# Routing, roots and input statistics of two lanes kept in shared tiles

## The diff under test

The tiles of routing, roots and input statistics hold eight tiles (`LT`) instead of four for each lane, and each small operation on them is issued once. The maxima, replacements and statistics are still issued for each tile. In the loop the diagonal of both lanes now comes ahead of the statistics of both lanes, which before alternated with it. The store of the roots waits for both lanes. The table `probs` of 16 columns, with its copy from `probs_q`, is gone: `match_replace` reads the 32 transposed columns, whose 24 padding columns ScalarE makes zero by a bias of -10000 ahead of its sigmoid.

```diff
-        probs = lanes("probs", [P, TILES, 16])
-        probsT = lanes("probsT", [P, P])
-        probs_q = lanes("probs_q", [P, TILES, Q])
+        probsT = sb("probsT", [P, LANES, P])
+        probs = sb("probs", [P, LT, Q])
...
-                    drains(af(probsT[g][:], at("route", g)[:, 0:P], ACT.Sigmoid), g, "route")
+                    drains(af(probsT[:, g, :], at("route", g)[:, 0:P], ACT.Sigmoid, bias=WT["pad_bias"][:]), g, "route")
...
                 for g in both:
                     drained(dve, i, g, "route")
-                    last = nc.vector.transpose(probs_q[g][:].rearrange("p j q -> p (j q)"), probsT[g][:])
+                front_step(i, nc.vector.transpose(probs[:].rearrange("p t q -> p (t q)"),
+                                                  probsT[:].rearrange("p g n -> p (g n)")))
+                stand_alone(dve)
+                for t in range(LT):
+                    last = nc.vector.max(top[:, t, :], probs[:, t, 0:E])
                 front_step(i, last)
+                stt(den[:], top[:, :, 0], 1e-20, top[:, :, 1], ALU.add, ALU.add)
+                front_step(i, nc.vector.tensor_copy(pick[:, :, 0:2], top[:, :, 0:2]))
                 stand_alone(dve)
-                for g in both:
-                    nc.vector.tensor_copy(probs[g][:, :, 0:E], probs_q[g][:, :, 0:E])
-                    for j in range(TILES):
-                        last = nc.vector.max(top[g][:, j, :], probs_q[g][:, j, 0:E])
+                nc.vector.reciprocal(den[:], den[:])
+                for t in range(LT):
+                    last = nc.vector.match_replace(rest[:, t, :], pick[:, t, :], probs[:, t, :], 0.0)
                 front_step(i, last)
+                tt(share[:], top[:, :, 0:2], den[:].unsqueeze(2).to_broadcast([P, LT, 2]), ALU.mult
+                   ).then_inc(both_done["share"], 1)
...
             def front_root(i):
 
-                for g in both:
-                    ready(dve, i, g, "root2")
-                    last = tt(picked[g][:], picked[g][:],
-                              share[g][:].unsqueeze(3).to_broadcast([P, TILES, 2, E]), ALU.mult)
+                ready_both(dve, i, "root2")
+                front_step(i, tt(picked[:], picked[:], share[:].unsqueeze(3).to_broadcast([P, LT, 2, E]), ALU.mult))
...
+            def front_stats(i, gs, passed_on):
+
+                of = tiles_of(gs)
+                for g in gs:
+                    dve.wait_ge(x_loaded[g], 16 * i + 16)
+                moments(i, [x_in[g][:, j, :] for g in gs for j in range(TILES)], stats_x[:, of, :], mv_x[:, of, :],
+                        passed_on)
...
                 front_root(i + 1)
                 for g in both:
-                    if more:
-                        front_stats(i + 2, g)
                     front_diag(i + 1, g)
+                if more:
+                    front_stats(i + 2, both, front_step)
                 tail_kvm(i)
                 start_grow(i + 1)
...
+            def front_rstd(i, gs):
+
+                of = tiles_of(gs)
+                ready(pool, i, gs[0], "mv0")
+                tt(rs_x[:, :, of], ve_x[:, :, of], minus_half[:, :, of], ALU.pow).then_inc(done["rstd0"][gs[0]], 1)
...
             def front_root(i):
 
-                for g in both:
-                    ready(pool, i, g, "share")
-                    tt(share[g][:], share[g][:], plus_half[:], ALU.pow).then_inc(done["root2"][g], 1)
+                ready_both(pool, i, "share")
+                tt(share[:], share[:], plus_half[:], ALU.pow).then_inc(both_done["root2"], 1)
```

More of the change, by code:

```diff
@@ L43 @@
 TURNS = B * T // (LANES * G)
+LT = LANES * TILES
 NH, HS = 2, 64
@@ L65 @@
 EARLY = {"WxT": P, "Ww": P, "WvT0": P, "Wo": P, "ident": P, "Wk0": P, "Wr0": P, "routerT": Q,
-         "head_cols": Q, "ln_g": 1, "ln_b": 1, "bw": 1, "bq": 1, "mu_r": 1, "mu_k": 1}
+         "head_cols": Q, "ln_g": 1, "ln_b": 1, "bw": 1, "bq": 1, "pad_bias": 1, "mu_r": 1, "mu_k": 1}
 LATE = {"level_mask": LOW * BLK // 2, "diag_mask": BLK, "w2": E * P, "WqT": P, "WkvT": 2 * P, "fWrT": P,
@@ L69 @@
 ROWS = {"bkv": 2 * P, "gamma": P, "beta": P}
-BIAS_AT = (0, 0)
+BIAS_AT = 0
 NORM_AT = (1, 2)
@@ L139, in build @@
         rest_r, rest_k = sb("rest_r", [P, 1]), sb("rest_k", [P, 1])
-        minus_half = sb("minus_half", [P, 2, TILES])
-        plus_half = sb("plus_half", [P, TILES, 2])
+        minus_half = sb("minus_half", [P, 2, LT])
+        plus_half = sb("plus_half", [P, LT, 2])
         x_in = lanes("x_in", [P, TILES, P])
@@ L149, in build @@
         rs = lanes("rs", [P, TILES])
[L150 to L155, removed]
+        stats_x = sb("stats_x", [P, LT, 6])
+        mv_x = sb("mv_x", [P, LT, 2])
+        ve_x = sb("ve_x", [P, 2, LT])
+        inv_x = sb("inv_x", [P, LT])
+        rs_x = sb("rs_x", [P, 2, LT])
+        bias_x = sb("bias_x", [P, LT])
         bias_y = lanes("bias_y", [P, TILES])
@@ L170, in build @@
         w1 = vw[1][:].rearrange("p j n -> p (j n)")
-        probs = lanes("probs", [P, TILES, 16])
-        probsT = lanes("probsT", [P, P])
-        probs_q = lanes("probs_q", [P, TILES, Q])
+        probsT = sb("probsT", [P, LANES, P])
+        probs = sb("probs", [P, LT, Q])
         diag_q = lanes("diag_q", [P, TILES, Q])
[L175 to L183, removed]
+        top = sb("top", [P, LT, E])
+        pick = sb("pick", [P, LT, E])
+        rest = sb("rest", [P, LT, Q])
+        den = sb("den", [P, LT])
+        gap = sb("gap", [P, LT, E])
+        share = sb("share", [P, LT, 2])
+        picked = sb("picked", [P, LT, 2, E])
+        root = sb("root", [P, LANES, E, TILES])
+        rootT = sb("rootT", [P, LT * E])
         cw_rows = [nc.dram_tensor(f"cw_rows{g}", (E, G), F32, kind="Internal").ap() for g in range(LANES)]
@@ L242, in build @@
         dve_passed = sem("dve_passed")
-        names = ["act_sq", "bias0", "bias2", "centred", "expert_out", "gate1", "share", "root2", "rootT", "kF_level", "k_tok", "ksq",
+        names = ["act_sq", "bias0", "bias2", "centred", "expert_out", "gate1", "kF_level", "k_tok", "ksq",
                  "mv0", "mv1", "mv2", "out", "rd", "ysum", "rF0", "rF_level", "rk", "rstd0",
@@ L248, in build @@
         done = {n: sems(n + "_done") for n in names}
+        both_done = {n: sem(n + "_both_done") for n in ("share", "root2", "rootT")}
+        first_step = sem("first_step")
         block = ctx.enter_context(nc.Block())
@@ L283, in ready, with ready_both, tiles_of @@
             eng.wait_ge(done[name][g], i * per + k)
+        def ready_both(eng, i, name):
+            eng.wait_ge(both_done[name], i + 1)
+        def tiles_of(gs):
+            return slice(gs[0] * TILES, (gs[-1] + 1) * TILES)
         @block.sync
@@ L322, in front_rows @@
             def front_rows(i):
+                ready_both(sp, i, "rootT")
                 for g in range(LANES):
-                    ready(sp, i, g, "rootT")
                     for q in range(4):
@@ L328, in front_rows @@
                             cw_rows[g].rearrange("e (j q b) -> q (e j) b", j=TILES, q=4)[q],
-                            rootT[g][32 * q:32 * q + 32, :])
+                            rootT[32 * q:32 * q + 32, 32 * g:32 * g + 32])
                         last.then_inc(rows_stored[g], 16)
@@ L678, in front_norm @@
             def front_norm(i, g):
-                ready(act, i, g, "bias0")
+                ready(act, i, 0, "bias0")
                 for j in range(TILES):
-                    last = af(xn[g][:, j, :], x_in[g][:, j, :], ACT.Identity, scale=rs_x[g][:, 0, j:j + 1],
-                              bias=bias_x[g][:, j:j + 1])
+                    t = g * TILES + j
+                    last = af(xn[g][:, j, :], x_in[g][:, j, :], ACT.Identity, scale=rs_x[:, 0, t:t + 1],
+                              bias=bias_x[:, t:t + 1])
                 last.then_inc(done["xn"][g], 1)
@@ L686, in front_norm @@
                 for j in range(TILES):
-                    last = af(zn[g][:, j, :], xn[g][:, j, :], ACT.Copy, scale=rs_x[g][:, 1, j:j + 1])
+                    t = g * TILES + j
+                    last = af(zn[g][:, j, :], xn[g][:, j, :], ACT.Copy, scale=rs_x[:, 1, t:t + 1])
                 last.then_inc(done["zn"][g], 1)
@@ L829, in _ @@
                 tail_norm(TURNS - 1, g)
-        DVE_STEPS, DVE_FRONT_STEPS = LANES * 8, LANES * 5 + 8
+        DVE_STEPS, DVE_FRONT_STEPS = LANES * 8, 5 + 8
         @block.vector
@@ L846, in _, with moments @@
             front_step, front_steps = passing(dve, dve_front_step, DVE_FRONT_STEPS)
-            def moments(i, g, src, st, out, passed_on):
-                for j in range(TILES):
-                    last = nc.vector.bn_stats(st[g][:, j, :], src[:, j, :])
+            lane1_step, lane1_steps = passing(dve, first_step, 5)
+            def moments(i, srcs, st, out, passed_on):
+                for t, src in enumerate(srcs):
+                    last = nc.vector.bn_stats(st[:, t, :], src)
                 passed_on(i, last)
                 stand_alone(dve)
```

(95 more changed lines are left out.)

## The program it belongs to

```python
x = L0_attn_x                                   # (32, 256, 128) float32
xn = _layernorm(x)
s = _L0_attn_ref(xn, ...)     # layernorm again, decaying recurrence over 256 tokens, 2 heads of 64
g = _silu(_L0_ffn_ref(xn, ...))
x = x + s * g
xn = _layernorm(x)
s = _L1_attn_ref(xn, ...)     # linear attention, 16 heads of 8, layernorm
g = _silu(_L1_ffn_ref(xn, ...))                 # token shift, r * relu(k)^2
x = x + s * g

# in _L0_ffn_ref: two of eight experts for every token
router_probs = sigmoid(xf @ router_w.T)
top_w, sel = top_k(router_probs, 2)
top_w = top_w / (top_w.sum(-1, keepdims=True) + 1e-20)
y = square(relu(xf @ W1e)) @ W2e                # every expert
out = einsum('etd,te->td', y, cw)               # cw holds top_w at sel, else 0
```

## The kernel as it stood

| What | Before |
| --- | --- |
| time, median of 3 runs | 629.85 us (629.62 to 634.19) |
| profiled execution, its own time | 629.26 us |
| its span in the trace | 627.5 us |
| mean granted TensorE clock | 0.973 of full speed |
| TensorE matmul busy | 561.7 us (90%) |
| VectorE busy | 515.3 us (82%) |
| ScalarE busy | 398.1 us (63%) |
| GpSimd busy | 360.7 us (57%) |
| GpSimd power on 128x4, L1197 | x32, mean 1017 ns |
| GpSimd power on 128x8, L1238 | x16, mean 1770 ns |

### One profiled run, no edit

The page is one execution under the profiler, slowest core; times in us unless marked ns, Lnnn a source line. Parts: engine busy times, 40 slices in busy tenths (PEclk is TensorE's granted clock), DMA queues, the critical chain, the costliest instruction groups (busy, mean ns, idle before and its releaser), DMA issues. The chain is left out here.

```text
span 627.5 us, 17359 instructions
## 1 busy us (share of the span) xinstructions
PE 561.7 (90%) x6186; PEld 464.8 (74%) x6186; DVE 515.3 (82%) x1575; ACT 398.1 (63%) x830; POOL 360.7 (57%) x383
## 2 busy tenths in 40 slices
PE   4759999999979999999989999899999999899680
PEld 3448977788668977789667887789777986689470
DVE  6778389987999789987999879997999879687755
ACT  5617757566946769368755669378675769438252
POOL 4666147952696446953577525973569526764205
PEclk9969999999999999999999999999999999999795
DMA  7055013522145030631243120640325311540101
GB/s 249 3 169 137 1 34 83 148 46 69 34 146 127 1 101 12 184 79 31 71 136 107 31 79 23 160 113 13 89 62 163 51 34 34 150 125 1 33 2 33
DMA packets 47489, 49.69 MB, mean 79 GB/s; under 512 B 5952, under 2 KB 30528, under 8 KB 47296
## 3 DMA queue, kind: packets, MB, share of 16 engines
q1 hardware_dynamic: 47424, 48.74, 27.8%
HBM read 44.27 MB, written 4.46 MB: 78 GB/s over the span
## 5 line engine op out<-in xcount | busy, mean ns | idle before, releaser
L657 ACT ACTIVATE act_sq<-u 128x512 f32<-128x512 f32 x128 | 76.1, 624 | 107.9 <-DVE u L902 83.6
L466 PEld LDWEIGHTS bank_y<-late,act_sq 128*128 128x128 f32 x1024 | 124.3, 192 | 5.4
L1226 POOL TENSOR_TENSOR kF<-kF,tot 128x256 f32<-128x256 f32 x96 | 90.1, 958 | 63.6 <-PE bank_c L443 32.3
L466 PE MATMUL bank_y<-late,act_sq 128*128 128x128 f32 x1024 | 124.6, 275 | 0.0
L893 DVE TENSOR_TENSOR rF<-rF,tot 128x512 f32<-128x512 f32 x96 | 87.8, 948 | 15.3 <-PE bank_c L443 11.7
L902 DVE SCALAR_TENSOR_TENSOR u<-bank_h,cw_b 128x512 f32<-128x512 f32 x128 | 83.5, 682 | 17.8 <-PE bank_h L459 17.3
L457 PE MATMUL bank_h<-xnT_hi,w_hi 128*128 128x512 f32 x128 | 59.0, 461 | 5.6 <-DVE att L1073 4.2
L1197 POOL TENSOR_TENSOR rs<-ve,minus_half 128x4 f32<-128x4 f32 x32 | 32.5, 1017 | 54.8 <-DVE ve L861 52.1
L1298 POOL TENSOR_TENSOR o_out<-att,x 128x512 f32<-128x512 f32 x16 | 20.8, 1300 | 64.2 <-DVE att L1095 64.2
L458 PE MATMUL bank_h<-xnT_hi,w_lo 128*128 128x512 f32 x128 | 51.1, 399 | 0.0
L459 PE MATMUL bank_h<-xnT_lo,w_hi 128*128 128x512 f32 x128 | 51.1, 399 | 0.0
(11 more groups left out here) (162 smaller groups left out, 1411.4 us busy)
## 6 DMA issues: line engine op xcount, KB each, us to landing
cw_b<-cw_rows SPq DMA_DIRECT2D x128, 256.0 KB, 4.4
x_in<-x SPq DMA_DIRECT2D x16, 256.0 KB, 3.2
x_res<-x SPq DMA_DIRECT2D x16, 256.0 KB, 3.2
out<-o_out SPq DMA_DIRECT2D x16, 256.0 KB, 2.3
late<-in_late SPq DMA_DIRECT2D x1, 1024.0 KB, 8.0
cw_rows<-rootT SPq DMA_DIRECT2D x64, 4.0 KB, 1.4
vw<-in_w SPq DMA_DIRECT2D x1, 512.0 KB, 6.2
early<-in_early SPq DMA_DIRECT2D x1, 483.0 KB, 4.9
```

Source lines behind the costliest of these rows:

```text
L466: last = mm(at("moe", g)[:, j * P:(j + 1) * P], act_sq[g][:, j * P:(j + 1) * P], w2[:, e, :], start=(e == 0 and j == 0), stop=(e == E - 1) ...
L657: af(act_sq[g][:], u[g][:], ACT.Square).then_inc(done["act_sq"][g], 1)
L1226: tt(left, left, pairs(g, l)[:, :, 1:2].to_broadcast([P, G // (2 * half), half]), ALU.mult).then_inc(done["kF_level"][g], 1)
```

## On the chip

Run time went down by 1.5%.

| What | Kernel before | Changed kernel |
| --- | --- | --- |
| time, first comparison | 631.09 us (629.62 to 634.19, 4 runs) | 621.45 us (621.18 to 623.23, 4 runs) |
| ratio | | 0.9852, 95% interval 0.9816 to 0.9888 |
| span of the profiled execution | 627.5 us | 619.3 us |
| its own time | 629.26 us | 621.18 us |
| mean granted TensorE clock | 0.973 | 0.972 |

The account below looks back on a forecast made before the run. VectorE was taken to set the pace where the change acts, with GpSimd's power and kF holding the turn afterwards. About 1.0 us in each of seven turns plus 1.5 us in the opening made 8.5 us: 621.5 us, range 614 to 627.5.

Parts of the forecast that it names:

- Where the change acts: In a turn of about 74 us, VectorE, busy almost without a gap from 294.8 to 330.9 us, sets the pace.
- How much VectorE saves: In each turn, VectorE has about 3.8 us less to do, from routing, roots and statistics; most of it turns into waiting.
- Routing and roots: On VectorE, 1.8 us shorter, with the table copies of 1.21 and 1.03 us gone and part of the waiting only moved.
- The statistics: On VectorE, one group with the diagonal ahead of it saves some 2 us more of small operations and waits.
- What holds the turn after that: GpSimd: one power of 3.1 to 3.3 us replaces 1.81 and 1.64 us; kF of level 0 ends some 0.9 us sooner.
- How much a turn gains: About 1.0 us in each of seven turns, as TensorE's level 1 and the experts follow kF of level 0.
- The opening: Ahead of the turns, where routing stands on the path: 1.5 us shorter.
- The strongest way to slower: Lane 0's power waits for lane 1's statistics; if those come only at 322.5 us, each turn is 0.8 us longer: 635.5 us.

## Review

### Why the prediction was right

The kernel was forecast at 621.5 us and took 621.45 us; the range and the side were right. That the two agree so closely is luck. The forecast took 8.5 us off 629.85 us; the medians lie 9.6 us apart and the traces 8.2 us. The sum behind it has a wrong step, takes savings of VectorE from the wrong places, and leaves out a gain and a loss in the main parts that nearly cancel.

A turn has a tail, in which the second layer of one turn is interleaved with the front of the next, and a main part of experts and recurrence. In the traces a tail goes from VectorE's first product of sig to the end of its last division of the context.

**Where the change acts: right.** VectorE was said to set the pace of the tail, with chains of ScalarE, TensorE and GpSimd close behind that would turn most of its gain into waiting. VectorE is busy 22.7 us less over the kernel (515.3 to 492.6 us), and the span is 8.2 us shorter. In the kernel before VectorE came late to the sums for kvm, and found them ready:

```profile
323.87 0.42 DVE L1051 TENSOR_TENSOR kvm<-bank_y,late 128x256 f32<-128x256 f32 x1
```

In the changed kernel it waits in its tail:

```profile
308.75 0.32 DVE L979 STREAM_TRANSPOSE diag_q<-bank_c 128x128 f32<-128x128 f32 x1 [0.99 <-PE bank_c L413]
...
316.04 0.43 DVE L1057 TENSOR_TENSOR kvm<-bank_y,late 128x256 f32<-128x256 f32 x1 [0.67 <-PE bank_y L507]
...
318.73 0.69 DVE L1066 TENSOR_TENSOR f<-bank_h,r 128x512 f32<-128x512 f32 x1 [0.20 <-PE bank_h L405]
```

These waits end with TensorE's products, and TensorE waits for ScalarE's drains (0.60 and 0.47 us ahead of the sums for kvm). ScalarE's last drain in that stretch starts 26.7 us into the tail, against 26.6 us before. So there is a floor, and it does not move with VectorE's work: with routing and roots grouped but the statistics left as before, and with the statistics grouped but routing and roots left as before, VectorE was busy 31.1 to 31.4 us in a tail of turns 2 to 6; with both it was 30.1 us; and all these tails took 34.0 to 34.2 us. That ScalarE's drains and TensorE's products behind them are the floor is read from the waits; no run shortened either.

**How much VectorE saves: the size was right for a long tail only, and the places were wrong.** VectorE was to have 3.8 us less to do in a turn. It is busy 3.7 us less than in a long tail of the kernel before (33.8 to 30.1 us), from which the forecast was read, but 2.1 us less than in a short one (32.1 us). Routing and roots were forecast 1.8 us shorter, chiefly by the two table copies of 1.21 and 1.03 us, and are 2.4 us shorter. But with the copies alone put back they were 0.2 us longer again (9.73 instead of 9.56 us, beside 11.99 us before): where a copy no longer waits for GpSimd, a later operation does, and the rest of the saving comes from issuing one operation for two lanes. The statistics, which were to save some 2 us with the diagonal ahead of them, save no time themselves: they take 4.6 us together, against twice 2.2 us in a short tail, since two of their small operations now wait for GpSimd's xnT_lo (0.68 and 0.95 us).

**What holds the turn after that: wrong.** GpSimd, through its one power and kF of level 0, was said to decide what is kept. The power took 2.90 us, a little under the estimate of 3.1 to 3.3 us. But with the power moved behind kF, so that kF was ready 1.5 us sooner, TensorE's level 1 began 0.2 us later and no tail became shorter (34.34 instead of 34.17 us, 622.61 us in all). Level 1 comes behind TensorE's other products: in the changed kernel TensorE works without a gap from its second sums for kvm, 26.2 us into the tail, through the ffn and the context to level 1. In the kernel before it waited for VectorE's product f of the ffn there, 1.83 us in a long tail and 0.27 us in a short one. The second lane of the first expert waits another 0.63 us for VectorE's last division:

```profile
323.00 0.48 PE L468 MATMUL bank_h<-xnT_hi,w_hi 128*128 128x512 f32 x1 [0.63 <-DVE att L1079]
```

**How much a turn gains: right on average, for another reason.** One microsecond was forecast in each of seven turns; the two traces give 0.84 us in the tails and 0.04 us in the main parts. No turn gained the mean: the first tail gained 0.4 us, the three short ones 0.45 us each, the two long ones 2.1 us each and the last none. The main cause of the measured gain is this: the kernel before came to the last small operation of the statistics just as GpSimd started xnT_lo, and where GpSimd went first, that operation took 1.28 us instead of 0.17 us, the tail 36.25 us instead of 34.63 us, and the main part behind it 37.4 us instead of 36.7 us, 2.3 us in all. In the trace compared here that came twice: 4.6 of the 8.2 us. The changed kernel has its statistics elsewhere and its tail at the floor, and doesn't pay this. It is not the length of the operation alone: with only routing and roots grouped, lane 1's took 1.20 us in every turn, and the tails were at the floor. The prediction knew from the copies that VectorE waits for GpSimd's products, but took one turn of the trace, a long one, for all turns.

That also says why the ratio was 0.985 in one comparison and 0.9915 in the other. The changed kernel took 621.45 and 621.7 us; the kernel before took 631.09 us in one and 626.98 us in the other. In its second trace it had one long tail instead of two, at otherwise equal lengths, and a span 2.2 us shorter. Without any long tail its span would be about 622.9 us (an estimate, 627.5 less twice 2.3 us), 3.6 us above the changed kernel's 619.3 us. That is the lasting part of the gain; the rest is the number of collisions in the runs beside it.

**Main parts: not forecast.** In the first four they are 2.2 us shorter in all, 1.4 us of it behind the two long tails. This gain can be lost by timing alone: with only routing and roots grouped the tails were as short, but VectorE's pair of products rF for the recurrence met ysum, GpSimd's sum of att and xn, and took 3.80 us instead of 2.40 us; the main parts took 37.9 us, and the kernel 626.29 us, level with the kernel before. With ysum taken one step later in that same kernel the main parts were 36.4 to 36.6 us, and it took 622.43 us. With only the statistics grouped and behind the diagonals the pair took 1.64 us, and that kernel, with the copies still in, was as fast as the whole change (620.71 us, ratio 0.9926).

**The opening** was forecast 1.5 us shorter and is 1.9 us shorter. **Given back, and not forecast:** 1.9 us in the fifth and sixth main parts together (75.19 instead of 73.34 us), where TensorE stood for 1.87 us in the midst of level 1 and for 0.80 us later. The first of these ended 2.25 us after a packet of its instructions had begun to load; why that packet came so late is open. The strongest way to slower, lane 0's power waiting for lane 1's statistics, did not come about: the statistics were done at 314.95 us, 26.3 us into the tail, 0.2 us behind xnT_lo.

### What to carry to other kernels

Where VectorE and GpSimd work side by side, look at several turns, not one: an operation with two lengths (0.17 and 1.28 us here) is a race that the next edit can win or lose, and that moves the baseline from run to run. Before taking operations off a busy engine, find what its next wait would be; here 2.1 us of VectorE's work came off a short tail, and only 0.45 us of the tail lay above the floor. An operation that is long because it waits is worth less than its length: the two copies of 2.2 us were worth 0.2 us. If an edit makes one stage faster and the whole no faster, compare the pairs of operations that now coincide, and move the one with slack.

### What the runs showed of the hardware

An operation of VectorE that waits for GpSimd doesn't always get in at GpSimd's next gap. In the kernel with only routing and roots grouped, VectorE's first rF product of the main part, which started at 330.11 us, was under way for 3.20 us: it ended behind a short product on GpSimd and both of ysum (2.52 us). In the changed kernel the same product started with the same distance to GpSimd's products, within 0.03 us in turns 2 to 4, and took 0.73 us. So the starts that the trace gives do not tell which case comes, and each kernel showed one case in its first four turns. In the kernel before the order of the starts did tell: the rF product took 0.96 us where it started 0.36 us ahead of ysum, and 1.61 to 1.65 us where it started 0.2 us behind it.

TensorE can stand in the middle of a run of products for its instructions. At one product, the 53rd of 64 in level 1 behind tail 5, it stood for 0.62 to 1.88 us in the seven traces with a part of the change, and went on 2.2 to 2.4 us after a packet of 16 KB had started on the DMA queue for instructions. That the wait is for this packet is read from these distances.

The times of the kernel before lie in groups, as far apart as one long tail and its main part (2.3 us by the trace): in the last comparison 624.5 to 625.0 us, 626.1 to 627.5 us, 629.1 to 629.9 us and 631.85 us. The two executions with a trace fit: 627.21 us with one long tail, 629.26 us with two. The changed kernel's eight runs there lie within 619.5 and 623.1 us.
